# Key-value state sums on 64-column halves of the array, in two PSUM banks instead of three

## The chip, the cores and the metric

The kernel runs on the eight cores of one Trainium2 chip, each with the same program on its own tokens. The metric is the device time of the slowest core in microseconds (us), the median of three runs. Engines: PE is TensorE, DVE VectorE, ACT ScalarE, POOL GpSimd, SP SyncE (which issues the DMAs). PEld is TensorE's weight load.

## The reference, cut to what matters

```python
xn = _layernorm(x)                                   # x: 4 x 1024 x 128
def attn(x):                                         # 16 heads, D = M = 64
    q, k, v = _heads(x @ wq.T), _heads(x @ wk.T), _heads(x @ wv.T)
    phi_q, phi_k = _phi(q, omega), _phi(k, omega)    # exp(proj - norm) / sqrt(M)
    kv_cumsum = jnp.cumsum(jnp.einsum('bhnm,bhnd->bhnmd', phi_k, v), axis=2)
    k_cumsum = jnp.cumsum(phi_k, axis=2)
    out = jnp.einsum('bhnm,bhnmd->bhnd', phi_q, kv_cumsum)
    z = 1.0 / (jnp.einsum('bhnm,bhnm->bhn', phi_q, k_cumsum) + 1e-06)
    return heads_together(out * z[..., None]) @ wo.T + bo
def ffn(x):                                          # 8 experts, top 2, hidden 192
    y = jnp.einsum('neh,ehc->nec', silu(x @ W1) * (x @ W3), W2)
    return jnp.einsum('nec,ne->nc', y, comb)
x = x + attn(xn) + ffn(xn)
```

The causal sum over tokens runs over the whole sequence: each token's output needs, for each head, the 64 x 64 sum of phi_k v over all earlier tokens, and the 64 sums of phi_k.

## The kernel before, in words

A sequence of 1024 tokens is shared by two cores. Each core has eight tiles of 128 tokens: four of the prefix (the other half of the sequence, or zeros, with `flag` 0 or 1) and four of its own. The state sum of a head is 64 rows (features) by 65 columns (64 values and one for the sum of the features). Two heads make a pair; there are eight pairs.

**First stage, a fixed order of 12 steps.** Steps 0 to 3 make the key features of the prefix tiles, steps 4, 6, 8, 10 the keys of an own tile, steps 5, 7, 9, 11 its queries. A step has two units (halves of 512 columns): `raw` and `project` on PE (L992 to L994, three products of 512 columns in fp32r each), a square on ACT (L566), a sum and the exponent's argument on DVE (L783, L793), the exponential on ACT (L576). The results of PE go through a ring of PSUM banks, in an order listed by hand (`order`); a product waits until the earlier one in its bank has been read. The features of an own tile are turned over on PE (`turn`, L1099) and copied out by DVE (keys, L803) or ACT (queries, L612).

**The state sums.** `prefix_state` makes the sum over the prefix: for each pair one product of `x_phi` and `wv_full` (L1068) and one with `flag` (L1071), in step 5 and in two parts: the banks but the last after unit 10, the last bank after unit 11. `add_to_state` (L1086) adds an own tile's `phi` times `v_own`, for tiles 4, 5 and 6, after the second unit of steps 5, 7 and 9. Both take a pair's 128 feature columns as weights, and stream both heads' values (130 columns): the result has 128 partitions (head 0's features, head 1's features) by 130 columns, of which two blocks of 64 x 65 are wanted, and the two blocks across the heads are not used. Three pairs fit into a bank, so the eight pairs take three banks (0 to 2), of 3, 3 and 2 pairs. These products are plain fp32, and each has two records in the profile. ACT's `take_state` (L604) copies the two blocks of each bank into `state`, after the prefix and after each of the three tiles: two activations a bank. Bank 2 also holds two products beforehand (`aside`: one `fold` and the gate's logits).

**The gate.** DVE picks the two experts in small operations on 128 x 32 elements, one after the other through a semaphore: the second choice (`gate_second`: L829, L812 to L816, L832) stands in DVE's order at the end of step 5, ahead of the copies of the first turned keys (L803). Meanwhile POOL splits the large weights into a high and a low part (`split`: L456 and L458), an operation of up to 128 x 1536 elements each.

**Second stage.** For each pair, scores (L1184) on 64-row halves of the array (one head on each, into two different banks), outputs (L1195 with the state, L1202 with the masked scores), the transposes (L1218) and the output projection; beside them the experts' products (L992 to L994).

Of the kernel before, what the change touches and what calls it, by code (L numbers as in the profile page):

```python
# [7 lines left out]
def linear_attention_plus_moe(nc, x, has_prefix, omega_t, wq, wk, wq_t, wk_t, wv_t, wo_t, bo, wr, w1, w3, w2, gate_rows, out):  # L8
# [8 lines left out]
    ACT, ALU, AX = mybir.ActivationFunctionType, mybir.AluOpType, mybir.AxisListType  # L17

    P = 128
# [4 lines left out]
    HEAD = omega_t.shape[0] // 2  # L24
# [3 lines left out]
    HALF = 512  # L28
# [5 lines left out]
    HIDDEN = BLOCKS * P // EXPERTS  # L34
    VAL = HEAD + 1
    PAIR_VAL = 2 * VAL
    PAIRS_IN_BANK = HALF // PAIR_VAL
    STATE_BANKS = -(-PAIRS // PAIRS_IN_BANK)
    LN_EPS = 1e-5

# [4 lines left out]
    with ctx:  # L45
        def sb(name, shape, dt=F32, while_in=ctx):
            return while_in.enter_context(nc.sbuf_tensor(name, shape, dt))
# [24 lines left out]
        phi_sum = sb("phi_sum", [P, INNER], while_in=before_turns)  # L72
        x_phi = sb("x_phi", [P, INNER], while_in=before_turns)
# [4 lines left out]
        v_own = sb("v_own", [P, OWN, HEADS * VAL])  # L78
# [4 lines left out]
        flag = sb("flag", [P, 2])  # L83
# [37 lines left out]
        wv_full = sb("wv_full", [P, INNER], while_in=making)  # L121
        wv_low = sb("wv_low", [P, INNER], F32R, making)
        wv_high = sb("wv_high", [P, INNER], F32R, making)
        phi = sb("phi", [P, 2, INNER], while_in=making)
# [20 lines left out]
        psum = ctx.enter_context(nc.psum_tensor("psum", [P, 8, HALF], F32))  # L145


        state_bank = range(STATE_BANKS)
        ring = range(STATE_BANKS, 8)

        H, G, Y, SCORES, OUT, ATT = 0, 1, 2, slice(3, 5), slice(5, 7), 7

# [95 lines left out]
        def keys_step(tile):  # L248
            return tile if tile < FIRST_OWN else FIRST_OWN + 2 * (tile - FIRST_OWN)
# [29 lines left out]
        def turn_engine(j):  # L279

            step = FIRST_OWN + j // HALVES
            return 0 if is_keys(step) or step == STEPS - 1 else 1

        def turns_before(j):

            return sum(turn_engine(i) == turn_engine(j) for i in range(j + 1))
# [22 lines left out]
        aside = [("fold", HALVES), ("gate", 0)]  # L309
        in_ring = [product for product in order if product not in aside]  # L310

        def bank_of(product):
            return state_bank[-1] if product in aside else ring[in_ring.index(product) % len(ring)]

        def left(product):

            kind, i = product
            return {
                "fold": lambda: (fold_low, i + 1),
                "x": lambda: (x_low_ready, i + 1),  # L320
                "raw": lambda: (squared, i + 1),
                "arg": lambda: (arg_ready, i + 1),
                "v": lambda: (v_ready, i + 1),
                "gate": lambda: (gate_taken, 1),
                "gate_turn": lambda: (gate_copied, 1),
                "turn": lambda: (turn_ready[turn_engine(i)], turns_before(i)),
            }[kind]()

        def earlier_in_bank(product):
            in_bank = [other for other in order if bank_of(other) == bank_of(product)]  # L330
            n = in_bank.index(product)
            return in_bank[n - 1] if n else None

        def last_in_bank(bank):
            return [product for product in order if bank_of(product) == bank][-1]
# [12 lines left out]
        def pairs_of(b):  # L348
            return range(b * PAIRS_IN_BANK, min(PAIRS, (b + 1) * PAIRS_IN_BANK))

        def sums_made(tile, b):

            return (tile - FIRST_OWN + 1) * STATE_BANKS + b + 1
# [12 lines left out]
        def turned_from(j):  # L366
            return psum[:, bank_of(("turn", j)), :].rearrange("p (a n) -> p a n", n=P)
# [171 lines left out]
        def _(act):  # L539
# [51 lines left out]
            def take_state(tile, banks=state_bank):  # L591

                t = state_after[tile]
                if t == 0:
                    act.wait_ge(consts, STATE_CONSTS)
                for b in banks:
                    act.wait_ge(state_psum, sums_made(tile, b))
                    n = len(pairs_of(b))
                    sums = psum[:, b, 0:n * PAIR_VAL].rearrange("p (a e) -> p a e", e=PAIR_VAL)
                    kept = state[:, t, b * PAIRS_IN_BANK * PAIR_VAL:(b * PAIRS_IN_BANK + n) * PAIR_VAL]  # L600
                    kept = kept.rearrange("p (a e) -> p a e", e=PAIR_VAL)
                    for h in range(2):
                        of_head, vals = slice(h * HEAD, (h + 1) * HEAD), slice(h * VAL, (h + 1) * VAL)
                        last = nc.scalar.activation(kept[of_head, :, vals], sums[of_head, :, vals], ACT.Copy)  # L604
                    last.then_inc(state_ready, 1)

            def take_turn(step):
# [6 lines left out]
            def take_sums_and_turns(step):  # L614
                if is_keys(step) and tile_of(step) in state_after:
                    take_state(tile_of(step))
                take_turn(step)
# [15 lines left out]
            for step in range(STEPS):  # L633
# [17 lines left out]
                if step == PREFIX_STATE_STEP:  # L651
                    take_state(FIRST_OWN - 1, state_bank[:-1])
# [19 lines left out]
                if step == PREFIX_STATE_STEP:  # L672
                    take_state(FIRST_OWN - 1, state_bank[-1:])
# [308 lines left out]
        def _(pe):  # L982
            mm = nc.tensor.matmul
# [7 lines left out]
            def three(dst, w_high, w_low, r_high, r_low, begin=True, end=True):  # L991
                mm(dst, w_high, r_high, start=begin, stop=False, skip_group_check=not (begin and end))  # L992
                mm(dst, w_low, r_high, start=False, stop=False, skip_group_check=not (begin and end))  # L993
                return mm(dst, w_high, r_low, start=False, stop=end, skip_group_check=not (begin and end))  # L994
# [60 lines left out]
            def prefix_state(banks):  # L1055

                pe.wait_ge(x_phi_ready, HALVES)
                pe.wait_ge(phi_summed, HALVES * FIRST_OWN)
                pe.wait_ge(small_in, 48)
                for b in banks:  # L1060
                    if b == state_bank[-1]:

                        pe.wait_ge(*left(aside[-1]))
                    for pair in pairs_of(b):
                        col = (pair - pairs_of(b)[0]) * PAIR_VAL
                        at = slice(pair * P, (pair + 1) * P)
                        sums = psum[:, b, col:col + PAIR_VAL].rearrange("p (h e) -> p h e", e=VAL)
                        mm(sums[:, :, 0:HEAD], x_phi[:, at], wv_full[:, at].rearrange("p (h d) -> p h d", d=HEAD), start=(col == 0),  # L1068
                           stop=True, skip_group_check=True)

                        last = mm(sums[:, :, HEAD], phi_sum[:, at], flag[:, :], start=False, stop=True, skip_group_check=True)  # L1071
                    last.then_inc(state_psum, 1)

            def add_to_state(tile):

                step, t = keys_step(tile), tile - FIRST_OWN
                pe.wait_ge(phi_ready, HALVES * (step + 1))
                pe.wait_ge(v_ready, HALVES * (t + 1))
                if t == 0:
                    pe.wait_ge(consts, V_CONSTS)  # L1080
                for b in state_bank:

                    pe.wait_ge(state_ready, t * STATE_BANKS + b + 1)
                    for pair in pairs_of(b):
                        col = (pair - pairs_of(b)[0]) * PAIR_VAL
                        last = mm(psum[:, b, col:col + PAIR_VAL], phi[:, step % 2, pair * P:(pair + 1) * P],  # L1086
                                  v_own[:, t, pair * PAIR_VAL:(pair + 1) * PAIR_VAL], start=False, stop=True,
                                  skip_group_check=True)
                    last.then_inc(state_psum, 1)

            def turn(step):
# [136 lines left out]
            def up(n):  # L1228
                if n == 0:

                    pe.wait_ge(state_ready, OWN * STATE_BANKS)
                    pe.wait_ge(ffn_low_ready, 2)
                else:
                    pe.wait_ge(hid_ready, n)
                three(psum[:, H, :], w1_high[:, n, :], w1_low[:, n, :], x_high[:, own], x_low[:, own])
                three(psum[:, G, :], w3_high[:, n, :], w3_low[:, n, :], x_high[:, own], x_low[:, own]).then_inc(up_done, 1)
# [40 lines left out]
            for i in range(2):  # L1277
                pe.wait_ge(y_ready, i + 1)
                tokens_of_half = [slice((i * OWN // 2 + t) * P, (i * OWN // 2 + t + 1) * P) for t in range(OWN // 2)]
                for t, tok in enumerate(tokens_of_half):  # L1280
                    last = nc.tensor.transpose(psum[:, Y_TURNED[i], t * P:(t + 1) * P], y_t[:, tok], ident[:, :])  # L1281
                last.then_inc(y_turned, 1)
                pe.wait_ge(att_last_ready, i + 1)
                for t, tok in enumerate(tokens_of_half):
                    last = mm(psum[:, LAST[i], t * P:(t + 1) * P], att_last[:, tok], wo_last[:, :], start=True, stop=True)
# [66 lines left out]
```

## Time and profile before

| what | value |
|---|---|
| time, median of 3 runs | 159.48 us (159.25 to 159.59) |
| profiled execution, slowest core (core 0) | span 157.4 us; no time of its own beside it |
| spans of the eight cores | 155.5 to 157.4 us |
| PE busy | 143.2 us (91%), 884 matmul records |
| DVE / ACT / POOL busy | 101.5 / 74.4 / 58.6 us |
| mean granted TensorE clock, core 0 / cores 1 to 7 | 0.957 / 0.967 to 0.978 of full speed |

The span is from the first to the last instruction of the core; the time of a run has about 2.1 us more around it (159.48 less 157.4). A matmul's record has a duration with its latency in it (some 275 ns), and records overlap: what a stretch of matmuls costs is read from its length divided by their number, or from the chain, whose pieces don't overlap.

### The profile page before, as it was taken

Reading aid. Unit: us, or ns where it says so; the run is one execution under the profiler, and the core shown is the slowest. Engines: PE = TensorE matmul, PEld = TensorE weight load, DVE = VectorE, ACT = ScalarE, POOL = GpSimd, SP = SyncE. Lnnn points to the kernel's source line nnn. Section 1 sums busy time; section 2 is a strip of 40 time slices with the busy share of each in tenths; the row PEclk is TensorE's granted clock in tenths of the full one; section 3 lists DMA queues with packets and bytes.
Section 4 is the critical chain, followed back from the end, with each engine's and each line's share of the span. In section 5 each row is a group of like instructions: output and inputs, shape, how many; then the busy total and the mean of one; then the engine's idle time right before and its main releaser. Section 6 shows DMA issues by size and latency. Waiting matters only on the chain.

```text
span 157.4 us, 2447 instructions; the slowest of 8 cores (155.5 to 157.4 us)
## 1 busy us (share of the span) xinstructions
PE 143.2 (91%) x884; PEld 119.8 (76%) x884; DVE 101.5 (64%) x187; ACT 74.4 (47%) x145; POOL 58.6 (37%) x60
## 2 busy tenths in 40 slices
PE   7439999999998089999999999999999999999992
PEld 7338866676996068988988788978879797888882
DVE  1436899963659981678768766657466465656554
ACT  3234887864677025878888521324223242423110
POOL 6060287999999980000000041302233330233000
PEclk9956999999999956999999999999999999999999
DMA  3899991000000000000002365574000000000001
GB/s 99 172 271 291 330 313 75 2 4 2 2 0 4 0 0 0 0 0 0 4 15 37 78 153 134 112 188 96 0 0 4 0 4 0 0 0 4 0 0 67
DMA packets 9772, 9.68 MB, mean 62 GB/s; under 512 B 1024, under 2 KB 7968, under 8 KB 9760
## 3 DMA queue, kind: packets, MB, share of 16 engines
q1 hardware_dynamic: 9760, 9.53, 22.5%
q8 instruction: 7, 0.11, 0.3%
q14 instruction: 5, 0.04, 0.1%
HBM read 9.25 MB, written 0.28 MB: 61 GB/s over the span
## 4 chain that ended last, share of the span: by engine, by line
PE 61%; DVE 2%; issue 0%; DVEq 0%
PE psum L992 12%; PE psum L994 11%; PE psum L993 11%; PE psum L1202 9%; PE psum L1184 5%; PE psum L1195 5%; PE psum L1099 4%; PE psum L1086 2%; PE psum L1218 2%; DVE q_t L803 1%; DVE x_out L978 1%; DVE x_y L973 0%; DVE y_t L967 0%; PE psum L1281 0%; PE psum L1118 0%
## 5 line engine op out<-in xcount | busy, mean ns | idle before, releaser
L536 POOL TENSOR_TENSOR hid_w<-hid,expert_w 128x512 f32<-128x512 f32 x12 | 15.6, 1299 | 69.9 <-DVE hid L929 66.0
L783 DVE TENSOR_REDUCE half_norm<-sq 128x8 f32<-128x512 f32 x24 | 16.3, 681 | 11.3 <-ACT sq L566 11.3
L566 ACT ACTIVATE sq<-psum 128x512 f32<-128x512 f32 x24 | 14.3, 598 | 12.6 <-PE psum L994 12.2
L706 ACT ACTIVATE hid_high<-hid_w 128x512 fp32r<-128x512 f32 x12 | 7.6, 632 | 24.7 <-POOL hid_w L536 24.7
L793 DVE SCALAR_TENSOR_TENSOR arg<-half_norm,psum 128x512 f32<-128x512 f32 x24 | 16.5, 687 | 2.3 <-ACT phi L576 0.4
L576 ACT ACTIVATE phi<-arg 128x512 f32<-128x512 f32 x24 | 14.9, 626 | 2.2 <-DVE arg L793 2.1
L1202 PE MATMUL psum<-v_own,masked 128*128 128x65 f32 x128 | 15.2, 272 | 0.0
L1202 PEld LDWEIGHTS psum<-v_own,masked 128*128 128x128 f32 x128 | 14.9, 192 | 0.0
L699 ACT ACTIVATE silu<-psum 128x512 f32<-128x512 f32 x12 | 7.2, 597 | 15.0 <-PE psum L994 15.0
L929 DVE TENSOR_TENSOR hid<-psum,silu 128x512 f32<-128x512 f32 x12 | 8.3, 691 | 8.4 <-ACT silu L699 8.4
L895 DVE TENSOR_TENSOR masked<-psum,causal 128x1024 f32<-128x1024 f32 x8 | 9.8, 1224 | 5.8 <-PE psum L1184 5.7
L992 PE MATMUL psum<-wk_high,x_high 128*128 128x512 f32 x16 | 8.2, 512 | 5.3 <-DVE k_t L803 5.3
L504 POOL TENSOR_TENSOR phi_sum<-phi_sum,phi 128x512 f32<-128x512 f32 x8 | 10.2, 1289 | 3.6 <-ACT phi L576 3.6
L458 POOL TENSOR_TENSOR w_low<-w_raw,w_high 128x1536 fp32r<-128x1536 f32 x3 | 10.4, 3477 | 0.2
L992 PE MATMUL psum<-x_high,w_high 128*128 128x512 f32 x24 | 10.2, 423 | 0.0
L1184 PEld LDWEIGHTS psum<-q_t,k_t 64*128 64x128 f32 x128 | 7.9, 187 | 3.0 <-issue 2.3
L1184 PE MATMUL psum<-q_t,k_t 64*128 64x128 f32 x128 | 9.6, 286 | 0.2 <-DVE q_t L803 0.2
L994 PE MATMUL psum<-x_low,w_high 128*128 128x512 f32 x24 | 9.5, 394 | 0.0
L993 PE MATMUL psum<-x_high,w_low 128*128 128x512 f32 x24 | 9.4, 391 | 0.0
L1099 PE MATMUL psum<-ident,phi 128*128 128x128 f32 x64 | 9.2, 291 | 0.0
L992 PEld LDWEIGHTS psum<-wk_high,x_high 128*128 128x128 f32 x16 | 3.3, 203 | 7.5 <-DVE k_t L803 5.7
L1099 PEld LDWEIGHTS psum<-ident,phi 128*128 128x128 f32 x64 | 8.2, 151 | 0.8 <-issue 0.2
(150 smaller groups left out, 337.4 us busy)
## 6 DMA issues: line engine op xcount, KB each, us to landing
w_raw<-w SPq DMA_DIRECT2D x3, 768.0 KB, 11.1
expert_w<-gate_rows SPq DMA_DIRECT2D x8, 256.0 KB, 9.8
expert_w<-gate_rows SPq DMA_DIRECT2D x8, 128.0 KB, 10.5
wk_rows<-wk SPq DMA_DIRECT2D x2, 256.0 KB, 5.3
wk_raw<-wk_t SPq DMA_DIRECT2D x2, 256.0 KB, 5.6
wq_rows<-wq SPq DMA_DIRECT2D x1, 512.0 KB, 5.9
wq_raw<-wq_t SPq DMA_DIRECT2D x2, 256.0 KB, 7.1
wv_full<-wv_t SPq DMA_DIRECT2D x2, 256.0 KB, 8.6
```

The costliest lines, as they stand in the source:

```text
L458: nc.gpsimd.tensor_tensor(low_part[:, at], raw_part[:, at], high_part[:, at].bitcast(F32), ALU.subtract).then_inc(ready, 1)
L536: nc.gpsimd.tensor_tensor(hid_w[:, n % 2, :], hid[:, n % 2, :], expert_w[:, n, :], ALU.mult).then_inc(weighted, 1)
L566: nc.scalar.activation(sq[:, u % 2, :], psum[:, bank_of(("raw", u)), :], ACT.Square).then_inc(squared, 1)
L576: nc.scalar.activation(phi[:, step % 2, half * HALF:(half + 1) * HALF], arg[:, u % 2, :], ACT.Exp).then_inc(phi_ready, 1)
L783: nc.vector.tensor_reduce(half_norm[:, u % 2, :], sq[:, u % 2, :].rearrange("p (h d) -> p h d", d=HEAD), AX.X, ALU.add).then_inc(norm_read ...
L793: nc.vector.scalar_tensor_tensor(arg[:, u % 2, :].rearrange("p (h d) -> p h d", d=HEAD), half_norm[:, u % 2, :].unsqueeze(2).broadcast_to( ...
L992: mm(dst, w_high, r_high, start=begin, stop=False, skip_group_check=not (begin and end))
L993: mm(dst, w_low, r_high, start=False, stop=False, skip_group_check=not (begin and end))
L994: return mm(dst, w_high, r_low, start=False, stop=end, skip_group_check=not (begin and end))
L1099: last = nc.tensor.transpose(bank[:, i * P:(i + 1) * P], phi[:, step % 2, pair * P:(pair + 1) * P], ident[:, :])
L1184: last = mm(psum[:, SCORES.start + h, at], k_t[of_head, pair, at], q_t[of_head, pair, at], start=True, stop=True)
L1202: last = mm(part[:, h * VAL:(h + 1) * VAL], masked[:, pair % 2, h, t, :], v, start=False, stop=True, skip_group_check=True)
```

## The change

Each pair's product becomes two, one for each head: 64 feature columns as weights, that head's 65 columns (or 64, and 1 with `flag`) streamed, the result on 64 columns of the array and 64 PSUM partitions, head 0 on partitions 0 to 63, head 1 on 64 to 127. Both heads use the same 65 columns of the bank, so seven pairs fit into one: the sums take two banks, of 7 and 1 pairs. The ring stays at banks 3 to 7, and bank 2 is left to the two products of `aside` (until the second stage uses it for other sums, for which `up(0)` now waits on the gate's logits).

```diff
-    PAIRS_IN_BANK = HALF // PAIR_VAL
+    PAIRS_IN_BANK = HALF // VAL
...
-        ring = range(STATE_BANKS, 8)
+        ASIDE = STATE_BANKS
+        ring = range(ASIDE + 1, 8)
...
-            return state_bank[-1] if product in aside else ring[in_ring.index(product) % len(ring)]
+            return ASIDE if product in aside else ring[in_ring.index(product) % len(ring)]
...
-                    sums = psum[:, b, 0:n * PAIR_VAL].rearrange("p (a e) -> p a e", e=PAIR_VAL)
+                    sums = psum[:, b, 0:n * VAL].rearrange("p (a e) -> p a e", e=VAL)
...
-                        last = nc.scalar.activation(kept[of_head, :, vals], sums[of_head, :, vals], ACT.Copy)
+                        last = nc.scalar.activation(kept[of_head, :, vals], sums[of_head, :, :], ACT.Copy)
...
-                    if b == state_bank[-1]:
-
-                        pe.wait_ge(*left(aside[-1]))
                     for pair in pairs_of(b):
-                        col = (pair - pairs_of(b)[0]) * PAIR_VAL
-                        at = slice(pair * P, (pair + 1) * P)
-                        sums = psum[:, b, col:col + PAIR_VAL].rearrange("p (h e) -> p h e", e=VAL)
-                        mm(sums[:, :, 0:HEAD], x_phi[:, at], wv_full[:, at].rearrange("p (h d) -> p h d", d=HEAD), start=(col == 0),
-                           stop=True, skip_group_check=True)
-
-                        last = mm(sums[:, :, HEAD], phi_sum[:, at], flag[:, :], start=False, stop=True, skip_group_check=True)
+                        col = (pair - pairs_of(b)[0]) * VAL
+                        for h in range(2):
+                            at = slice((2 * pair + h) * HEAD, (2 * pair + h + 1) * HEAD)
+                            mm(psum[h * HEAD:(h + 1) * HEAD, b, col:col + HEAD], x_phi[:, at], wv_full[:, at],
+                               start=(col == 0), stop=True, skip_group_check=True)
+                        for h in range(2):
+                            at = slice((2 * pair + h) * HEAD, (2 * pair + h + 1) * HEAD)
+                            last = mm(psum[h * HEAD:(h + 1) * HEAD, b, col + HEAD:col + VAL], phi_sum[:, at], flag[:, 0:1],
+                                      start=False, stop=True, skip_group_check=True)
...
-                        col = (pair - pairs_of(b)[0]) * PAIR_VAL
-                        last = mm(psum[:, b, col:col + PAIR_VAL], phi[:, step % 2, pair * P:(pair + 1) * P],
-                                  v_own[:, t, pair * PAIR_VAL:(pair + 1) * PAIR_VAL], start=False, stop=True,
-                                  skip_group_check=True)
+                        col = (pair - pairs_of(b)[0]) * VAL
+                        for h in range(2):
+                            head = 2 * pair + h
+                            last = mm(psum[h * HEAD:(h + 1) * HEAD, b, col:col + VAL], phi[:, step % 2, head * HEAD:(head + 1) * HEAD],
+                                      v_own[:, t, head * VAL:(head + 1) * VAL], start=False, stop=True,
+                                      skip_group_check=True)
...
                     pe.wait_ge(state_ready, OWN * STATE_BANKS)
+                    pe.wait_ge(*left(aside[-1]))
```

The first place is PE's order in step 5, before: the end of the second unit (unit 11), the last bank of the prefix's sum, and tile 4's sums. Rows of L1068, L1071 and L1086 are the state's.

```order
L992 MATMUL psum<-fq_high,x_high 128x512 [waits arg_ready,fold_low]
L993 MATMUL psum<-fq_high,x_low 128x512
L994 MATMUL psum<-fq_low,x_high 128x512
L1068 MATMUL psum<-wv_full,x_phi 128x2x64 [waits small_in,gate_taken,phi_summed,x_phi_ready]
L1071 MATMUL psum<-flag,phi_sum 128x2
L1068 MATMUL psum<-wv_full,x_phi 128x2x64
L1071 MATMUL psum<-flag,phi_sum 128x2
L1086 MATMUL psum<-v_own,phi 128x130 [waits consts,state_ready,v_ready,phi_ready]
L1086 MATMUL psum<-v_own,phi 128x130 x2
L1086 MATMUL psum<-v_own,phi 128x130 [waits state_ready]
L1086 MATMUL psum<-v_own,phi 128x130 x2
L1086 MATMUL psum<-v_own,phi 128x130 [waits state_ready]
```

The same place in the changed kernel, whose lines are one to two higher:

```order
L993 MATMUL psum<-fq_high,x_high 128x512 [waits arg_ready,fold_low]
L994 MATMUL psum<-fq_high,x_low 128x512
L995 MATMUL psum<-fq_low,x_high 128x512
L1066 MATMUL psum<-wv_full,x_phi 64x64 [waits small_in,phi_summed,x_phi_ready]
L1066 MATMUL psum<-wv_full,x_phi 64x64
L1070 MATMUL psum<-flag,phi_sum 64x1 x2
L1088 MATMUL psum<-v_own,phi 64x65 [waits consts,state_ready,v_ready,phi_ready]
L1088 MATMUL psum<-v_own,phi 64x65 x13
L1088 MATMUL psum<-v_own,phi 64x65 [waits state_ready]
L1088 MATMUL psum<-v_own,phi 64x65
```

Here one pair of the prefix is left where there were two, the wait on the gate's logits is gone, and tile 4's sums are 16 products in two groups (14 and 2) where they were 8 in three.

The second place is ACT's order in step 5, before: the copies of the first two banks of the prefix's sum (L604) stand ahead of unit 11's square (L566).

```order
L566 ACTIVATE sq<-psum 128x512 [waits norm_ready,raw_psum]
L576 ACTIVATE phi<-arg 128x512 [waits phi_summed,x_phi_psum,arg_ready]
L604 ACTIVATE state<-psum 64x3x65 [waits state_psum,consts]
L604 ACTIVATE state<-psum 64x3x65
L604 ACTIVATE state<-psum 64x3x65 [waits state_psum]
L604 ACTIVATE state<-psum 64x3x65
L566 ACTIVATE sq<-psum 128x512 [waits norm_ready,raw_psum]
```

The same place in the changed kernel:

```order
L567 ACTIVATE sq<-psum 128x512 [waits norm_ready,raw_psum]
L577 ACTIVATE phi<-arg 128x512 [waits phi_summed,x_phi_psum,arg_ready]
L605 ACTIVATE state<-psum 64x7x65 [waits state_psum,consts]
L605 ACTIVATE state<-psum 64x7x65
L567 ACTIVATE sq<-psum 128x512 [waits norm_ready,raw_psum]
```

Four copies of three heads each have become two of seven heads, which wait for all seven pairs of the bank.

## Rows read from the trace of the kernel before

**Rows 1.** The page: span, and PE's busy time.
```profile
span 157.4 us, 2447 instructions; the slowest of 8 cores (155.5 to 157.4 us)
...
PE 143.2 (91%) x884; PEld 119.8 (76%) x884; DVE 101.5 (64%) x187; ACT 74.4 (47%) x145; POOL 58.6 (37%) x60
```

**Rows 2.** Busy time by stretch: from:to, length, engines with instructions, granted clock, DMA.
```profile
50.50:55.80 5.30, 0.01 (x1) 0.01 (x1) 5.16 (x7) 0.60 (x1) 5.14 (x5) 0.94 0.00 0
...
55.80:88.00 32.20, 32.20 (x172) 27.68 (x173) 21.46 (x37) 24.74 (x49) 2.87 (x1) 0.90 0.05 9
...
40.65:43.22 2.57, 2.57 (x25) 2.57 (x24) 1.40 (x3) 1.29 (x4) 2.45 (x2) 1.00 0.01 3
```

**Rows 3.** Timeline of DVE: start, length in us, operation, idle time before it.
```profile
45.62 0.69 DVE L793 SCALAR_TENSOR_TENSOR arg<-half_norm,psum 128x512 f32<-128x512 f32 x1
46.23 0.93 DVE L829 SCALAR_TENSOR_TENSOR logits<-first,logits 128x32 f32<-128x32 f32 x1
...
47.42 3.31 DVE L813 TENSOR_TENSOR pick<-logits,top 128x32 f32<-128x32 f32 x1
50.77 0.84 DVE L814 TENSOR_TENSOR pick<-pick,rank 128x32 f32<-128x32 f32 x1
...
51.86 1.90 DVE L816 TENSOR_TENSOR second<-pick,best 128x32 f32<-128x32 f32 x1
53.79 1.34 DVE L832 TENSOR_TENSOR gap<-top 128x4 f32<-128x4 f32 x1
55.06 1.27 DVE L803 COPY k_t<-psum 128x512 f32<-128x512 f32 x2
```

**Rows 4.** Timeline of POOL, the splits of the weights.
```profile
42.23 3.48 POOL L458 TENSOR_TENSOR w_low<-w_raw,w_high 128x1536 fp32r<-128x1536 f32 x1
45.65 1.47 POOL L456 CAST w_high<-w_raw 128x1536 fp32r<-128x1536 f32 x1
47.20 3.49 POOL L458 TENSOR_TENSOR w_low<-w_raw,w_high 128x1536 fp32r<-128x1536 f32 x1
50.63 0.93 POOL L456 CAST wo_high<-wo_raw 128x896 fp32r<-128x896 f32 x1
51.64 2.07 POOL L458 TENSOR_TENSOR wo_low<-wo_raw,wo_high 128x896 fp32r<-128x896 f32 x1
53.66 1.46 POOL L456 CAST w_high<-w_raw 128x1536 fp32r<-128x1536 f32 x1
55.20 3.47 POOL L458 TENSOR_TENSOR w_low<-w_raw,w_high 128x1536 fp32r<-128x1536 f32 x1
```

**Rows 5.** The chain that ended last, in order of time: start, length, piece.
```profile
64.63 1.79 PE psum L1086 x16
...
67.30 0.23 PE psum L992
...
96.54 1.09 PE psum L1184 x16
97.64 0.43 PE psum L992
```

**Rows 6.** One line's weight loads, and groups by line and shape.
```profile
91.81 0.97 PEld L1184 LDWEIGHTS psum<-q_t,k_t 64*128 64x128 f32 x16 [0.37 <-DVE masked L895]
...
L1202 PE MATMUL psum<-v_own,masked 128*128 128x65 f32 x128 | 15.2, 272 | 0.0
...
L1184 PEld LDWEIGHTS psum<-q_t,k_t x128: 182/188/188, 88.6 to 142.8; 64*128 64x128 f32 x128
```

**Rows 7.** ACT beside the prefix's sum, and its copies by size.
```profile
43.42 0.67 ACT L604 ACTIVATE state<-psum 64x195 f32<-64x195 f32 x2 [0.61 <-PE psum L1071]
44.22 0.60 ACT L566 ACTIVATE sq<-psum 128x512 f32<-128x512 f32 x1
...
L589 ACT ACTIVATE x_phi<-psum x2: 592/599/606, 39.1 to 39.5; 128x512 f32<-128x512 f32 x2
```

**Rows 8.** Core 1's timeline: the same DVE operation as L829 above.
```profile
46.68 0.88 DVE L829 SCALAR_TENSOR_TENSOR logits<-first,logits 128x32 f32<-128x32 f32 x1
```

## The prediction

> **What bounds the kernel now.** I read the page first: PE is busy for 143.2 of the 157.4 us of the slowest core's span [rows 1], so a change on PE counts wherever PE is the one that others wait for. The busy times by stretch then show where it is not. From 55.8 to 88.0 us PE has no idle time at all, and its mean granted clock there is 0.90 of full speed; from 50.5 to 55.8 it does nothing for 5.3 us [rows 2]. The timeline of DVE shows who ends that gap: the copy of the turned keys (L803) starts at 55.06, behind a row of tiny operations of the gate which take 0.93, 3.31, 0.84, 1.90 and 1.34 us for 128 x 32 elements or fewer [rows 3]. Laid beside the timeline of POOL [rows 4], each of these ends within 0.05 us of the end of a large POOL operation: 47.16 and 47.12, 50.73 and 50.69, 51.61 and 51.56, 53.76 and 53.71, 55.13 and 55.12. So a gate operation that comes while POOL works waits until POOL's operation is over, and the gate goes on by one POOL operation at a time. POOL's splits don't depend on PE here. The reader is to see that the restart of PE at 55.8 is set by POOL's timetable, and that PE may be earlier or later before 50.5 without moving it, within bounds worked out below.
>
> The state sums lie on both sides of this gap. Ahead of it: the prefix's sum in two parts, and tile 4's sums. Behind it, in the stretch in which PE never rests: the sums of tiles 5 and 6, two batches of 16 records, each 1.79 us on the chain [rows 5].
>
> **What one record costs now.** 1.79 us by 16 is 0.112 us for a record with 128 columns of weights and 130 streamed. The masked products (L1202) stream only 65 columns over 128 columns of weights and take 15.2 us by 128 records, 0.119 us each [rows 6]. The prefix's records, half of which stream 2 columns, take 2.57 us by 24, 0.107 us [rows 2]. Streaming less thus saves nothing: 128 columns of weights cost about 0.11 us whatever is streamed over them. The change doubles the records (8 to 16 products for a tile, 16 to 32 for the prefix, two records each) and halves the weights' columns of each. All depends on whether the two heads' records, on different columns of the array but the same rows, run at the same time.
>
> **How split products run in this trace.** No record here is split by columns. The nearest is the scores (L1184), two heads on two 64-row halves. Their 16 weight loads take 0.97 us from the first start to the last end, with 0.188 us for one: 0.97 less 0.19, by the 7 steps between 8 pairs, is 0.112 us for two records [rows 6]. So halves by rows do run side by side, 0.056 us a record. The batch takes 1.09 us on the chain, 8 steps of 0.112 are 0.90, so going over to the split array costs about 0.19 us; and the first matmul behind it takes 0.43 us where such a one otherwise takes 0.23 [rows 5], another 0.20 us to come back.
>
> **The sum.** By halves of columns, a step is two records, one for each head, with 64 columns of weights and 65 streamed. If they run side by side like the scores, a step costs half of the 0.112 us that double the columns take, 0.056 us. The bounds: 0.056 us for two records (side by side) and 0.112 us for two (one after the other, each half as long as today's). I take the lower, by the row nearest to it, the scores.
> - A batch behind the gap: 16 steps of 0.056 are 0.90, with 0.19 and 0.20 for the two switches 1.29 us, against 1.79 now. That is -0.50 us a batch, two batches, -1.0 us, all of it on the path [rows 2, 5]. If columns need no switch, it is -1.8 us.
> - The prefix's first part: 7 pairs of 4 steps, 1.57 us, with the switches 1.96, against 2.57 for 6 pairs [rows 2]. PE is 0.6 us earlier. ACT is not: it can copy only when all seven pairs are there. Two copies of 195 columns take 0.67 us, 0.33 each, and 512 columns take 0.60 [rows 7], so 455 columns take some 0.56 and two 1.1 us. PE starts this part at about 40.8 and has the seven pairs at 40.8 + 0.2 + 1.6 = 42.6; ACT copies until 43.8, and unit 11's square, which starts at 44.22 now [rows 7], starts at 43.8. The gate's L829 moves from 46.23 to 45.8 us, still inside POOL's cast of 45.65 to 47.12 [rows 3, 4], so it ends at 47.16 as before: gain 0.
> - The prefix's second part and tile 4's sums: about 1.2 us less on PE, given to the gap, which gets longer and ends at the same time. Gain 0. Cover: POOL's splits; with them gone it would be worth the 1.2 us.
> - ACT's copies behind the gap: per tile 1.1 us for seven pairs and 0.5 for the last against 1.95 for six copies now, but begun when 14 of 16 steps are done. They end about 0.5 us earlier, as PE does; no new wait. The wait on the gate's logits moved to `up(0)` and the two waits on `state_ready` in place of three are on things long done: 0. The ring of banks is the same: 0. No DMA is added or moved.
>
> Sum: -1.0 us on the span of 157.4, 156.4. The median is 2.1 us above the span of the profile, so 159.48 - 1.0 = **158.5 us**.
>
> The Trainium skill (TensorEngine Tiling (Array Packing), Key Properties) says that different tiles can load weights and multiply in parallel, which no run here shows for tiles that share their rows.
>
> **Rivals.**
> 1. *Weight loads of the two halves come one after the other* (same rows, and only the loads bound these products). A step is 0.112 us, so nothing is gained and each batch pays the switches: +0.39 us, two batches, +0.8 us. Ahead of the gap it decides more. The prefix's first part takes 7 x 0.45 + 0.39 = 3.5 us against 2.57, its seven pairs are there at 44.2, ACT copies until 45.3, and the square comes 1.1 us later than now. L829 then comes at 47.3. It must come before POOL's cast ends at 47.12, that is by less than 0.89 us later (0.8 to 0.9 on core 1 as well, where it starts at 46.68 and takes 0.88 [rows 8]). Behind that point it waits for the split from 47.20 to 50.69, each further gate operation gets the next POOL operation, and the last, L832, ends with the split of 55.20 to 58.67 [rows 4]. PE restarts 3.55 us later: 159.48 + 3.55 + 0.8 = 163.8 us. It is a single threshold, missed by 0.2 us in my arithmetic. For it: nothing in the trace shows two weight loads sharing rows at once, and the scores' pair loads together no more weights than one full load. Against it: the scores' halves overlap cleanly.
> 2. *The same, with the threshold kept* (ACT or PE 0.2 us quicker than I reckon): only the switches remain, 159.48 + 0.8 = 160.3 us.
> 3. *One POOL operation earlier.* L829 must come before 45.65 us, 0.58 us earlier than now; I get 0.4. If it does on every core, the gate ends with the POOL operation of 51.64 to 53.71 in place of the one that ends at 55.12, 1.4 us earlier: 159.48 - 1.0 - 1.4 = 157.1 us. ACT's late copy of seven pairs speaks against it.
> 4. *A weight load on shared rows waits for the matmul before it.* In the trace loads run under matmuls even on the full array: between 40.65 and 43.22 both PE and PEld are busy for all 2.57 us [rows 2]. If halves lost that, a record would take its load and its stream one after the other, about 0.11 us: a batch 3.5 + 0.4 = 3.9 us, +2.1 each, +4.2, and +3.55 at the gap, 167.2 us. The Trainium skill (TensorE: Matmul & The Clock Gate, Part 3: Packing small matmuls — row/col tiling, "What overlaps and what doesn't") says that weight loads overlap matmuls in flight only when their row group differs, and here both heads use all rows. By that rule the case is this one; rows 2 contradict it for the full array, so I give it little.
> 5. *Nothing comes of it*: halves by columns overlap, but the switches cost 0.4 us more a batch than those of the scores, or ACT's later copies hold PE up by as much. 159.4 us.
>
> **How the numbers follow.** Forecast (158.5): 0.54. Rival 1 (163.8): 0.20. Rival 2 (160.3): 0.10. Rival 3 (157.1): 0.07. Rival 4 (167.2): 0.04. Rival 5 (159.4): 0.05. A measurement of this kernel can tell about 0.2% (0.3 us) from no change. Faster: the forecast and rival 3, less a little for a step between the bounds, 0.59; the same: 0.07; slower: rivals 1, 2 and 4, 0.34. The range leaves out rival 4 and half of rival 3: from 157.4 (the forecast's own lower end, -1.8 for free switches, is 157.7) to 163.9. The forecast's own range is 157.7 to 159.0.
>
> **What would show it.** Right: tile 5's and tile 6's sums as 32 records in about 1.3 us each; pairs of records that start together; the gap of PE longer, about 7 us, and ended at the same time by L803; L829 at about 45.8, ending with POOL's cast. Wrong: the batches at 2.2 us (rivals 1, 2) or near 4 (rival 4); L829 behind the cast's end and L803 at 58.7 (rival 1); L803 at about 53.7 (rival 3). A longer gap could also change how long PE works at the lower clock afterwards, of which this profile has one sample a core; that would move the time by some tenths either way.

## The result, and the profile after

The changed kernel takes 0.996 of the time before, with a 95% interval of 0.994 to 0.998: about 0.6 us less (medians of 20 runs each: 158.76 us against 158.97 us). In some executions of either kernel the cores of a die show a lower granted clock and the time is longer; the ratios here leave these out, the medians don't. The forecast was a gain of 1.0 us. Two more measurements of the same pair gave 0.9974 (0.9945 to 1.0002) and 0.9991 (0.9963 to 1.002), that is 0.4 and 0.1 us, and both intervals reach 1. Over all of them the gain in the time is 0.4 us.

The slowest core of the profiled execution is core 2, with a span of 156.3 us. The page shows core 4, with 155.9 us:

```profile
span 155.9 us, 2598 instructions; the slowest of 8 cores (153.4 to 156.3 us)
...
PE 140.4 (90%) x964; PEld 115.6 (74%) x964; DVE 101.9 (65%) x187; ACT 72.7 (47%) x137; POOL 58.5 (37%) x60
```

PE has 80 matmul records more than in [rows 1] and is busy for 2.8 us less. What follows in this section is from core 2. The chain behind PE's restart, with the sums of tile 5 (L1088, L1086 before) and the transposes behind them:

```profile
64.53 0.23 PE psum L995
64.76 1.08 PE psum L1088 x32
65.84 1.02 PE psum L1101 x8
66.86 0.24 PE psum L993
```

Thirty-two records take 1.08 us where sixteen took 1.79 [rows 5]: the sixteen steps of 0.056 us (0.90) and the 0.19 us for the switch that the prediction took from the scores. The switch back shows in the transposes, 1.02 us for eight; without a switch ahead of them they take 0.87 to 0.88, as the next eight do in this kernel. Each batch saves 0.71 - 0.15 = 0.56 us. The weight loads overlap as well: 32 of up to 138 ns each would be 4.4 us one after the other.

```profile
L1088 PEld LDWEIGHTS psum<-v_own,phi x96: 132/138/138, 44.5 to 75.5; 128*64 128x64 f32 x96
```

From the start of tile 5's sums to the end it was 92.8 us (64.63 to 157.4, core 0), and is 91.5 us (64.76 to 156.3); the mean over the eight cores is 92.8 and 91.6 us.

Ahead of the gap, the timelines of ACT, DVE and POOL on the same core:

```profile
42.82 1.11 ACT L605 ACTIVATE state<-psum 64x455 f32<-64x455 f32 x2 [1.36 <-PE psum L1070]
43.96 0.60 ACT L567 ACTIVATE sq<-psum 128x512 f32<-128x512 f32 x1
...
45.83 1.47 POOL L457 CAST w_high<-w_raw 128x1536 fp32r<-128x1536 f32 x1
45.97 1.38 DVE L830 SCALAR_TENSOR_TENSOR logits<-first,logits 128x32 f32<-128x32 f32 x1
...
47.60 3.28 DVE L814 TENSOR_TENSOR pick<-logits,top 128x32 f32<-128x32 f32 x1
...
53.94 1.34 DVE L833 TENSOR_TENSOR gap<-top 128x4 f32<-128x4 f32 x1
55.21 1.27 DVE L804 COPY k_t<-psum 128x512 f32<-128x512 f32 x2
```

ACT's two copies of 455 columns take the 1.1 us that were worked out, and unit 11's square follows right behind them. The gate's first operation (L830, L829 before) starts 0.14 us after POOL's cast has started, where it was 0.58 us [rows 3, 4], and ends with the cast all the same. On the eight cores of this profile it starts 0.14 to 0.20 us after the cast has. From there on everything stands where it did: PE restarts 15.07 us behind the start of POOL's first cast on this core (15.11 before on core 0: PE restarts at 55.79, the cast begins at 40.68). The gap by the busy times:

```profile
48.89:55.94 7.05, 0.00 (x1) 0.00 (x1) 6.91 (x7) 0.60 (x1) 6.89 (x5) 0.71 0.00 0
```

It is 7.05 us long and was 5.30 [rows 2]. What PE gained ahead of it became idle time.

The granted clock of the gap, the last figure but two of the row, is 0.71 and was 0.94. The prediction left open whether a longer gap would also lengthen PE's work at the lower clock behind it. These profiles don't show that: in the mean of eight cores the clock of the gap falls from 0.89 to 0.74, but that of the 12 us behind it is 0.80 in both kernels. So the mean clock of the whole span, which falls from 0.973 to 0.965 over the runs of experiment 1, falls for the most part in a time in which PE has nothing to do.

### The profile page after: what moved, and what is told of

It reads as the page before. It is cut to its first block, busy times and chain, and to the rows that moved or that the text cites. A ratio compares the mean times of both kernels' runs of the same rounds, so it can differ in the third digit from the quotient of the medians.

```text
span 155.9 us, 2598 instructions; the slowest of 8 cores (153.4 to 156.3 us)
## 1 busy us (share of the span) xinstructions
PE 140.4 (90%) x964; PEld 115.6 (74%) x964; DVE 101.9 (65%) x187; ACT 72.7 (47%) x137; POOL 58.5 (37%) x60
## 4 chain that ended last, share of the span: by engine, by line
PE 60%; DVE 2%; issue 0%; DVEq 0%
PE psum L993 12%; PE psum L995 11%; PE psum L994 11%; PE psum L1204 9%; PE psum L1186 5%; PE psum L1197 5%; PE psum L1101 4%; PE psum L1220 2%; PE psum L1088 1%; DVE q_t L804 1%; DVE x_out L979 1%; DVE x_y L974 0%; DVE y_t L968 0%; PE psum L1284 0%; PE psum L1120 0%
## 5 line engine op out<-in xcount | busy, mean ns | idle before, releaser
L1197 PE MATMUL psum<-state,q_t 128*128 128x130 f32 x64 | 8.6, 277 | 0.0
L1101 PE MATMUL psum<-ident,phi 128*128 128x128 f32 x64 | 8.5, 275 | 0.0
```

The lines of the kernel that those rows point to most:

```text
L1101: last = nc.tensor.transpose(bank[:, i * P:(i + 1) * P], phi[:, step % 2, pair * P:(pair + 1) * P], ident[:, :])
L1197: mm(part, q_t[:, pair, t * P:(t + 1) * P], state[:, t, pair * PAIR_VAL:(pair + 1) * PAIR_VAL], start=(t % 2 == 0), stop=False, skip_group ...
```

## The experiments

All are compared with the kernel before in the same session. "Restart" is the start of the first matmul behind the gap.

**1. The change again**, twice (labels r1 and r9).

> The change itself, timed once more beside the kernel before. Theory: 1.1 us less behind the restart of PE on every core at an equal time at the lower clock (two batches, 0.55 us each with the transposes behind them), and nothing ahead of it, so a ratio of 0.993 (-1.1 us). Rival: 0.4 us of it is lost again somewhere (a longer gap, more time at the lower clock), and the ratio stays at 0.996, with the span from the restart of PE to the end shorter by less than 1 us at an equal time at the lower clock.

> The change once more, for the size of its effect. The trace has 1.1 us less from PE's restart to the end on every core. Theory: the mean of the cores' spans over all runs is 1.0 to 1.1 us below that of the kernel before, as in the first repeat (155.29 against 156.30), and the time, which belongs to the slowest of eight cores, is 0.4 to 1.1 us lower. Rival: the mean span is less than 0.8 us lower, so that something is lost on every core.

The ratios were 0.9974 (0.9945 to 1.0002) and 0.9991 (0.9963 to 1.002). Both lie above the 0.993 of the first theory, and the first is nearer to its rival's 0.996. Restart came 15.07 to 15.10 us behind POOL's first cast on all sixteen profiled cores. Over all runs with the cores' spans on record, 47 of before and 36 of the change, the mean of all core spans fell from 156.2 to 155.3 us, by 0.9 us; the span of each run's slowest core fell from 157.35 to 156.7, by 0.6; the time fell from 159.1 to 158.7, by 0.4. In the second repeat alone the mean fell by 0.7 us, which is its rival's case (less than 0.8), and the time by 0.1 us, where 0.4 to 1.1 was expected.

The profiles don't bear out that something is lost on every core. From the start of tile 5's sums to the end, the cores of before take 92.7 to 92.8 us, and those of the change, in its three profiles, 91.5 to 91.8 us on 23 of 24 cores and 92.1 on one: 1.1 us less on all but that one. The cores differ in two things that contain no changed product. POOL's first cast, by which the restart is timed, begins at 39.0 to 41.1 us before and at 38.5 to 42.1 us with the change. From the restart to tile 5's sums it is 7.4 to 8.8 us in both, by how long the lower clock lasts, in the mean 8.2 us before and 8.2, 8.0 and 8.3 us with the change. The slowest of eight keeps less of the gain: it lies 1.4 us above the mean of its run where it was 1.1, and the time has 1.98 us around that span where it had 1.72. Why it does was not found.

**2. The heads one after the other.** The loops over pairs and heads are exchanged in the tiles' sums of the changed kernel:

```diff
-                    for pair in pairs_of(b):
-                        col = (pair - pairs_of(b)[0]) * VAL
-                        for h in range(2):
+                    for h in range(2):
+                        for pair in pairs_of(b):
+                            col = (pair - pairs_of(b)[0]) * VAL
                             head = 2 * pair + h
```

> The change, but in each bank all products of head 0 come first and then all of head 1, so neighbouring records of the tiles' sums (14 and 14 of them in the large bank) sit on the same columns. Same records, same switches. Theory (two heads side by side make the gain): the first bank's 28 records go one after the other at 0.056 us, 1.6 us, a batch of about 1.9 us with its entry against 1.08; +0.8 us a batch, two batches, +1.6 us against the change, so +0.5 us against before, ratio 1.003. Rival (the gain comes from narrower weight loads alone, or the order does not matter): batch 1.08, ratio 0.993.

Measured 1.0051 (1.0033 to 1.007). The chain, with tile 5's sums:

```profile
65.01 1.72 PE psum L1088 x32
66.72 1.02 PE psum L1101 x8
```

The same 32 records take 1.72 us instead of 1.08. Against the change, the mean core span is 1.2 us longer (156.5 us against 155.3), where 1.6 was expected, since the batch was taken as 1.9 us. The gain comes from two heads that run side by side on different columns. At half the width a record costs half as much, 1.72 us by 32 against 1.79 by 16 before; there are twice as many, so narrower weights alone give nothing.

Against the kernel before, the time is 0.8 us longer, where 0.5 was expected. The batches don't account for it: with the transposes behind it one costs 1.72 + 1.02 us against 1.79 + 0.87, 0.08 us more, and the mean core span is 0.2 us longer. The rest lies in the slowest core and in the time around its span, and is not explained, as with the change. This is also the order that rival 1 feared: it priced a batch at +0.39 us, and the trace has +0.08.

**3. Three banks.** The kernel before with each head on its own 64 columns, but in the banks of before (130 columns a pair):

```diff
+                        for h in range(2):
+                            head = 2 * pair + h
+                            last = mm(psum[h * HEAD:(h + 1) * HEAD, b, col + h * VAL:col + (h + 1) * VAL],
+                                      phi[:, step % 2, head * HEAD:(head + 1) * HEAD],
+                                      v_own[:, t, head * VAL:(head + 1) * VAL], start=False, stop=True,
+                                      skip_group_check=True)
```

and the prefix's products likewise.

> The kernel before with each head's products on its own 64 columns, but in the three banks of before (130 columns a pair), so ACT copies as before, after three, three and two pairs. Theory: PE gains as in the change (32 records in about 1.1 us behind the restart). Ahead of the gap ACT no longer waits for seven pairs: the first part of the prefix's sum takes 1.7 us against 2.57, the square of unit 11 comes 0.8 us earlier than before, and the gate's first blocked operation comes before POOL's cast begins (0.58 us is the threshold). It then gets the POOL operation before, each of the others too, and PE restarts 1.4 us earlier, at 13.7 us behind the start of POOL's first cast where it is 15.1 now. Time -1.1 - 1.4 = -2.5 us against before, ratio 0.984. Rival: the gate doesn't move (DVE is held by something else), restart at 15.1, ratio 0.993 as the change.

Measured 0.9732 (0.9706 to 0.9758), 154.7 us: 4.3 us less than before, where 2.5 was expected. Its timelines of DVE and POOL (core 2):

```profile
44.35 0.50 DVE L829 SCALAR_TENSOR_TENSOR logits<-first,logits 128x32 f32<-128x32 f32 x1
44.89 0.19 DVE L812 TENSOR_REDUCE top<-logits 128x4 f32<-128x32 f32 x1
45.11 1.15 DVE L813 TENSOR_TENSOR pick<-logits,top 128x32 f32<-128x32 f32 x1
46.29 0.19 DVE L814 TENSOR_TENSOR pick<-pick,rank 128x32 f32<-128x32 f32 x1
...
46.74 3.12 DVE L816 TENSOR_TENSOR second<-pick,best 128x32 f32<-128x32 f32 x1
49.89 0.81 DVE L832 TENSOR_TENSOR gap<-top 128x4 f32<-128x4 f32 x1
50.63 1.28 DVE L803 COPY k_t<-psum 128x512 f32<-128x512 f32 x2
```

```profile
41.31 3.49 POOL L458 TENSOR_TENSOR w_low<-w_raw,w_high 128x1536 fp32r<-128x1536 f32 x1
44.74 1.47 POOL L456 CAST w_high<-w_raw 128x1536 fp32r<-128x1536 f32 x1
46.29 3.52 POOL L458 TENSOR_TENSOR w_low<-w_raw,w_high 128x1536 fp32r<-128x1536 f32 x1
49.76 0.93 POOL L456 CAST wo_high<-wo_raw 128x896 fp32r<-128x896 f32 x1
```

L829 starts 0.39 us ahead of the cast and ends with the operation before it (44.80). The other seven cores have 0.36 to 0.42 us. That is the threshold of rival 3, and it was in reach. Its price was wrong, since a second operation gets through as well. L813 ends with the cast (46.21), and L814 starts at 46.29 and takes 0.19 us: behind a cast POOL pauses for 0.08 us until its subtraction begins, and the operation that comes just then passes. In the kernel before, L813 ended with a subtraction (50.69), behind which the next cast had already begun (50.63), and L814 had to wait; L829 ended with a cast, but the reduction L812 came next, and the opening had passed when L813 came at 47.42 [rows 3, 4]:

```profile
47.20 0.19 DVE L812 TENSOR_REDUCE top<-logits 128x4 f32<-128x32 f32 x1
```

The timelines of experiments 4 and 5 have the same; no run changes the pause itself. So the gate ends two POOL operations earlier, and restart comes at 11.57 to 11.60 us behind POOL's first cast on all cores, 3.5 us earlier and not 1.4. Tile 5's sums take 1.08 us here too, so PE's gain doesn't need the two-bank layout.

**4. ACT's copy behind the square.** The changed kernel, with two lines exchanged in ACT's order:

```diff
-                if step == PREFIX_STATE_STEP:
-                    take_state(FIRST_OWN - 1, state_bank[:-1])
                 square(u + 1)
+                if step == PREFIX_STATE_STEP:
+                    take_state(FIRST_OWN - 1, state_bank[:-1])
```

> The change, with ACT's copy of the prefix's seven pairs moved behind unit 11's square in ACT's order (two banks, same products). Theory (what keeps the change from the restart that three banks get is only that ACT's late copy holds up that square): the square comes 0.4 us earlier than in the change, the gate's first blocked operation comes before POOL's cast begins, and PE restarts 11.6 us behind the start of POOL's first cast as with three banks, where it is 15.1 in the change; time 154.9 us, ratio 0.974. Rival (the layout in two banks is what matters): restart at 15.1 us and ratio 0.996.

Measured 0.9737 (0.9695 to 0.9778), 154.6 us, restart at 11.58 to 11.61 us on all cores. ACT's timeline on core 1, and PE's restart there:

```profile
43.73 0.60 ACT L567 ACTIVATE sq<-psum 128x512 f32<-128x512 f32 x1 [2.20 <-PE psum L995]
44.22 1.10 ACT L605 ACTIVATE state<-psum 64x455 f32<-64x455 f32 x2
...
52.52 0.50 PE L993 MATMUL psum<-wk_high,x_high 128*128 128x512 f32 x1 [2.57 <-DVE k_t L804]
```

The square comes 0.3 us earlier than in the change, and the gate's first operation (L830) starts 0.12 to 0.18 us before POOL's cast on the eight cores, where in the change it starts 0.14 to 0.20 us after it. So the threshold is the start of the cast, within these 0.3 us. The layout in two banks is not what kept the change from the 3.5 us; the copy of seven pairs ahead of the square is.

**5. Delays.** The changed kernel, with idle products on PE ahead of the prefix's sum (4 here, 9 in the second):

```diff
+                if banks[0] == state_bank[0]:
+                    pe.wait_ge(*left(aside[-1]))
+                    for _ in range(4):
+                        mm(psum[:, ASIDE, 0:P], omega_d[:, :], omega_d[:, :], start=True, stop=True)
```

> The change with four idle products of 128 columns (eight records, 0.9 us) on PE ahead of the prefix's sum in step 5. Theory: the gate's first blocked operation comes 0.9 us later than in the change, still inside POOL's cast, ends with it, and PE restarts at 15.1 us behind the start of POOL's first cast, as without the delay: time unchanged. Rival (PE's work ahead of the gap counts): restart and end 0.9 us later.

> The same with nine idle products (18 records, 2.0 us). Theory: the gate's first blocked operation comes 2.0 us later, behind the end of POOL's cast, gets the split behind it, and all later ones the next POOL operation each; PE restarts 18.6 us behind the start of POOL's first cast, 3.5 us later, ratio about 1.015 to before (+3.5 - 1.1 = +2.4 us). Rival (smooth): restart 2.0 us later or less, ratio 1.006 or less.

With four, in a single run: restart at 15.08 to 15.12 us, as without, in a gap of 6.12 us on the slowest core. With nine the expectation failed: 0.9941 (0.9916 to 0.9967), restart at 15.13 to 15.16 us, and a time not above that of the change. DVE on core 4 of the run with nine, whose POOL operations are those of before 1.8 us later:

```profile
49.64 2.92 DVE L830 SCALAR_TENSOR_TENSOR logits<-first,logits 128x32 f32<-128x32 f32 x1
...
52.81 0.62 DVE L814 TENSOR_TENSOR pick<-logits,top 128x32 f32<-128x32 f32 x1
53.46 0.19 DVE L815 TENSOR_TENSOR pick<-pick,rank 128x32 f32<-128x32 f32 x1
...
55.67 1.34 DVE L833 TENSOR_TENSOR gap<-top 128x4 f32<-128x4 f32 x1
```

L830 did miss the cast and waited for the subtraction behind it, as rival 1 had it. But then L814 ended with a cast, L815 passed through the opening behind it, and the gate had caught up. Being 0.9 or 2.0 us later than in the change costs nothing here; being 0.3 us earlier gains 3.5.

**6. POOL's splits held back**, in the kernel before, in the changed one (twice) and in the one with three banks:

```diff
+            pool.wait_ge(gate_gap, 1)
             split(ffn_in[0], w1_raw, w1_low, w1_high, ffn_low_ready, 1)
             split(ffn_in[1], w3_raw, w3_low, w3_high, ffn_low_ready, 1)
+            pool.wait_ge(gate_done, 1)
             split(wo_in, wo_raw, wo_low, wo_high, wo_low_ready, 1)
```

> The kernel before, with POOL's splits of w1 and w3 held back until the gate's second choice is made, and those of wo and w2 until the gate's weights are made, so that none of the gate's operations meets a large POOL operation. Theory: the gate's operations take about 0.2 us each, the 5.3 us gap of PE is gone, and with it the stretch at the lower clock behind it (3.1 to 6.2 us on the cores of the profile, half of it lost): -5.3 - 2.4 = -7.7 us, 151.3 us, ratio 0.95. Rival (the gap is made by something else than POOL, such as the chain of tiny operations itself): a gap of 3 us or more stays, ratio above 0.975.

> The change with POOL's splits held back in the same way. Theory (the gains ahead of the gap are hidden by the gap, no more): with the gap gone all of the shorter state sums count: 0.6 us in the prefix's first part, 1.2 us in its second part with tile 4's sums, 1.1 us for tiles 5 and 6, together 2.8 us less than the kernel before with the same splits. If that one stands at 0.95, this one stands at 0.933. Rival: ACT's late copy of seven pairs or another wait takes the place of the gap, and the difference is 1.1 us (0.943).

> Halves by columns in three banks, with POOL's splits held back. Theory: PE sets the pace once the gap is gone, and ACT's copies are hidden in either layout, so it stands where the two-bank one with late splits stands, within 0.3 us. Rival: the late copy of seven pairs holds up unit 11's square and with it DVE and PE; then three banks are 0.4 us or more faster.

> The change with POOL's splits held back, again, for a narrower interval: 0.937, and mean core span 10.3 us below that of the kernel before.

| kernel, splits held back | ratio (interval) | median us | mean core span |
|---|---|---|---|
| before | 0.9515 (0.9496 to 0.9535) | 151.4 | 148.5 |
| the change | 0.9368 (0.9308 to 0.9427) | 149.5 | 145.9 |
| the change, again | 0.9393 (0.9348 to 0.9438) | 149.9 | 145.8 |
| three banks | 0.941 (0.934 to 0.948) | 149.5 | 146.1 |

The gate's operations beside no split, in the changed kernel:

```profile
45.75 0.18 DVE L832 SCALAR_TENSOR_TENSOR logits<-first,logits 128x32 f32<-128x32 f32 x1
...
46.19 0.19 DVE L816 TENSOR_TENSOR pick<-logits,top 128x32 f32<-128x32 f32 x1
...
47.17 1.28 DVE L806 COPY k_t<-psum 128x512 f32<-128x512 f32 x2
```

They take 0.18 us where they took up to 3.31 [rows 3], the gap is gone, and with it the low clock behind it (in the kernel before with late splits the granted clock of the slowest core is 1.00 from 36 to 145 us): 7.6 us less for the kernel before, as worked out. On that base the change is worth 2.6 us in the mean core span (148.5 to 145.9), against 0.9 with the gap, where 2.8 was expected and 1.1 by the rival: what the gap had hidden. In the time it is 1.5 to 1.9 us by the medians, from four runs each and from two chips. The repeat's 10.3 us less than the kernel before in the mean core span is as expected. Two banks or three makes no difference that these runs can tell. With 149.5 to 149.9 us these versions are the fastest of the study, about 6% below the kernel before.

## Why the prediction was right or wrong

- **Halves by columns run side by side**: right, at the 0.056 us a step taken from the scores (1.08 us a batch). The runs show it directly, since the same records in another order take 1.72 us. Rival 4, in which weight loads on shared rows wait, had a batch at 3.9 us and is refuted by the same row: 32 loads of up to 138 ns each, together 4.4 us, fit into its 1.08 us. The Trainium skill (TensorE: Matmul & The Clock Gate, Part 3: Packing small matmuls — row/col tiling, "What overlaps and what doesn't") says that weight loads overlap matmuls in flight only when their row group differs. Here both heads use all rows and they overlap, so in this case the measurement decides against it.
- **The switches**: 0.19 us in, as taken; 0.15 us back instead of 0.20.
- **Two batches count, -1.0 us**: the trace has 2 x 0.56 = 1.1 us behind the restart. The term was right and the time was not: 0.6, 0.4 and 0.1 us in three measurements, 0.4 over all. What the sum lacked is the step from one core to the slowest of eight. About 0.9 us arrives in the mean span; the slowest core and the time around it give back half of that, and the cause stays open.
- **The time itself, 158.5 us**: near the measured 158.76 in part by luck. The sum started from 159.48 us, the median of three runs, and 20 runs of the same kernel have 158.97. A start 0.5 us too high made up for a gain 0.4 to 0.6 us too large.
- **Nothing ahead of the gap**: right; the gap grew from 5.30 to 7.05 us, and held-back splits show what it hid. The gate's first operation was put 0.15 us behind the cast's start, and came 0.14 to 0.20 us behind it.
- **The threshold ahead (rival 3)**: the place was right, 0.58 us away, and it was missed by 0.14 us on core 2. Its price, 1.4 us, was wrong; it is 3.5 us. The step that failed is "each further gate operation gets the next POOL operation".
- **The threshold behind (rival 1)**: the same step made its price wrong the other way, 3.55 us where nine idle products cost nothing. Its delay of 1.1 us against the kernel before lies between the two that were tried. Its other term, +0.39 us a batch, was too high as well: heads one after the other cost +0.08 in the trace. So that kernel's 0.8 us above before doesn't confirm the 0.8 of rivals 1 and 2, though the numbers agree.
- **ACT's copies "no new wait"**: right for the stretch behind the gap. Ahead of it the late copy cost nothing against before, but 4 us against what the same products give in another ACT order; the prediction saw the copy hold the square, and took it for harmless.

## What to carry to other kernels

Two fp32 matmuls like these, with 64 columns of weights each, can be put on two column halves of the array, in turn, and then cost one: keep the halves alternating, and batch them, since going over and back cost a third of a microsecond here. Before you count a gain, look for a gap behind it that another engine's timetable ends, and ask which operation would have to come how much earlier for that timetable to shift. In a queue, work that waits for the whole of a batch (here ACT's copy of seven pairs) should stand behind what the critical engine is waiting for.

## What the runs showed of the hardware that was not expected

DVE's operations with two operands in SBUF wait for the whole of a large POOL operation that reads SBUF, and end 0.04 us behind it, while DVE's reductions and those with one operand in PSUM don't wait (L812 takes 0.19 us beside POOL's subtraction from 47.20, L793 0.69 us beside the cast from 45.65 [rows 3, 4]). The Trainium skill says so (SBUF — State Buffer, "Who interferes with whom"), and the traces agree. Not expected was how much hangs on 0.08 us: the pause between POOL's cast and its subtraction lets a waiting operation through. Where an operation stood ready there, a gate that came earlier gained two POOL operations and not one, 3.5 us in place of 1.4 (experiments 3 and 4), and a gate that came 2.0 us later lost none (experiment 5).
